# One flat instruction order up to the first expert tile, in a cross-attention and mixture-of-experts kernel

## The edit

The instruction streams of TensorE, ScalarE, VectorE and GpSimd are written as one flat order each up to the first expert tile, and the order is another one. In particular:

- The context loads of sequences 4 to 7 are issued when the first gather of best rows has landed; expert b - 1's weights are issued when the gather of sequence b has landed.
- The third best-row gather is followed by the fourth and only then by a split of the shared weights.
- The expert choice stands on VectorE before shared_hid(4), and the rank count on TensorE after shared_up(5, 1), before shared_up(6, ...).
- The high and low parts of wd, wu and wg are interleaved with each other and with the last shared_silu and shared_hid pieces. The first tile waits for high parts first, and for low parts ahead of its products with them.
- The first rows' transpose stands before shared_down(0), where it stood behind it.

```diff
-            for b in range(1, B):
+            for b in range(1, 4):
+                load_ctx(b)
+
+            sp.wait_ge(best_landed[0], 16)
+            for b in range(4, B):
                 load_ctx(b)
...
-            with sp.Fori(0, E) as e:
...
+            for b in range(1, B):
+                sp.wait_ge(best_landed[b % 2], 16 * (b // 2 + 1))
+                load_expert(b - 1)
+                if b == B - 1:
+                    load_expert(b)
...
             gather_best(2)
+            gather_best(3)
             split_shared(0)
-            gather_best(3)
+            gather_best(4)
             split_shared(1)
-            gather_best(4)
...
+                    if first:
+                        pe.wait_ge(hi_ready, E)
...
+                        if first and m == DC:
+                            pe.wait_ge(split, E)
...
             pe.wait_ge(sh_hid_ready, 4)
             shared_up(5, 1)
-            second_half_up(SC)
-
-            pe.wait_ge(picked_ready, 1)
...
+            pe.wait_ge(x2_ready, 8)
+            count_ranks()
+            pe.wait_ge(sh_hid_ready, 5)
+            pe.wait_ge(hn_split, 8)
+            shared_up(6, 1)
...
+            pe.wait_ge(sh_silu_ready, 11)
+            rows_transpose(0, 0, 0)
             shared_down(0)
+            shared_down(1)
             pe.wait_ge(rows_ready, 1)
...
-            pe.wait_ge(gate_up_split, 2 * E)
-            pe.wait_ge(wd_split, E)
             up(0, at)
...
             shared_hid(3)
+            pick_experts()
             shared_hid(4)
             shared_hid(5)
...
+            shared_hid(10)
+            low_down(0)
+            low_down(1)
+            low_up(0)
+            low_down(2)
+            low_up(1)
+            shared_hid(11)
+            low_down(3)
+            rest_of_rowsT(0)
...
```

More of the change, by code:

```diff
@@ L893, in _ @@
-            pe.wait_ge(picked_ready, 1)
-            pe.wait_ge(consts_ready, N_CONST)
-            rank = bank(F1, L, E * B).rearrange("p (e b) -> p e b", e=E)
-            mm(rank, earlier_t[:, :], picked[:, :, :], start=True, stop=False)
-            for s in range(1, B):
-                mm(rank[:, :, s:B], ones_t[:, :], picked[:, :, 0:B - s], start=False, stop=s == B - 1)
-            for b in range(B):
-                last = mm(bank(M0, L, E), ones_t[:, :], picked[:, :, b], start=b == 0, stop=b == B - 1)
@@ L921, in shared_down, with row_table @@
+            def row_table():
+                for n in range(K * B):
+                    if n % B == 0:
+                        pe.wait_ge(hot2_ready, n // B + 1)
+                    last = mm(bank(M1, P, 2 * TILES), row_hot[:, n, :], tile_code[:, n, :, :], start=n == 0,
+                              stop=n == K * B - 1)
+                last.then_inc(table_ps, 1)
+            def shared_down(b):
                 for c, (c0, w) in enumerate(SCH):
@@ L940, in up @@
             def up(i, at):
+                first = isinstance(i, int) and i == 0
                 pe.wait_ge(xgT_hi_sb, i + 1)
-                for bnk, w_hi, w_lo, ready in ((G_BANK, wg_hi, wg_lo, gate_up_ps), (U_BANK, wu_hi, wu_lo, up_ps)):
+                for bnk, w_hi, w_lo, ready, hi_ready, split in ((G_BANK, wg_hi, wg_lo, gate_up_ps, gate_hi_ready, gate_split),
+                                                                (U_BANK, wu_hi, wu_lo, up_ps, up_hi_ready, up_split)):
+                    if first:
+                        pe.wait_ge(hi_ready, E)
                     parts = [(x_part, w_part, dc) for x_part, w_part in ((xgT_hi, w_hi), (xgT_hi, w_lo), (xgT_lo, w_hi))
@@ L972, in down @@
                 last.then_inc(down_ps, 1)
+            pe.wait_ge(consts_ready, 1)
+            pe.wait_ge(wq_landed, 16)
+            tokens_transpose(0)
+            transpose_square(M0, wq_sb)
+            tokens_transpose(1)
+            ctx_transpose(0, 0)
+            queries(0, 0)
+            ctx_transpose(0, 1)
+            queries(0, 1)
+            queries(1, 0)
+            scores(0)
+            queries(1, 1)
+            transpose_small()
+            pe.wait_ge(q_sb, 4)
+            tokens_transpose(2)
@@ new lines, in _ @@
+            pe.wait_ge(w_T, 3)
+            ctx_transpose(1, 1)
+            pe.wait_ge(best_at_ready, 1)
+            ctx_transpose(1, 0)
+            transpose_square(M1, wc_sb)
+            pe.wait_ge(kvT_sb[1], 2)
+            ctx_transpose(2, 1)
+            scores(1)
+            queries(2, 0)
+            best_transpose(0)
+            pe.wait_ge(kvT_sb[1], 3)
+            ctx_transpose(3, 1)
+            pe.wait_ge(best_at_ready, 2)
+            ctx_transpose(2, 0)
+            keys_values(0)
@@ new lines, in _ @@
+            scores(2)
+            logits(0, 0)
+            queries(2, 1)
+            pe.wait_ge(best_at_ready, 3)
+            ctx_transpose(3, 0)
+            best_transpose(1)
+            pe.wait_ge(kvT_sb[1], 4)
+            ctx_transpose(4, 1)
+            pe.wait_ge(q_sb, 6)
+            logits(0, 1)
+            scores(3)
+            keys_values(1)
+            probs_transpose(0, 0)
+            pe.wait_ge(kvT_sb[1], 5)
+            ctx_transpose(5, 1)
+            pe.wait_ge(kv_sb, 2)
@@ new lines, in _ @@
+            best_transpose(2)
+            probs_transpose(0, 1)
+            pe.wait_ge(probsT_sb[0], 1)
+            logits(1, 0)
+            pe.wait_ge(best_at_ready, 4)
+            ctx_transpose(4, 0)
+            pe.wait_ge(w_T, 4)
+            attend(0, 0)
+            pe.wait_ge(probsT_sb[1], 1)
+            logits(1, 1)
+            attend(0, 1)
+            keys_values(2)
+            scores(4)
+            probs_transpose(1, 0)
+            pe.wait_ge(kv_sb, 3)
+            attended_transpose(0)
@@ new lines, in _ @@
+            probs_transpose(1, 1)
+            pe.wait_ge(probsT_sb[0], 2)
+            logits(2, 0)
+            attend(1, 0)
+            pe.wait_ge(best_at_ready, 5)
+            ctx_transpose(5, 0)
+            heads_transpose(0)
+            pe.wait_ge(probsT_sb[1], 2)
+            logits(2, 1)
+            attend(1, 1)
+            pe.wait_ge(headsT_sb, 1)
+            best_transpose(3)
+            pe.wait_ge(kvT_sb[1], 6)
+            project(0)
+            keys_values(3)
+            scores(5)
@@ new lines, in _ @@
+            probs_transpose(2, 1)
+            probs_transpose(2, 0)
+            pe.wait_ge(kv_sb, 4)
+            attended_transpose(1)
+            pe.wait_ge(best_at_ready, 6)
+            ctx_transpose(6, 0)
+            pe.wait_ge(probsT_sb[1], 3)
+            logits(3, 1)
+            heads_transpose(1)
+            pe.wait_ge(probsT_sb[0], 3)
+            logits(3, 0)
+            pe.wait_ge(headsT_sb, 2)
+            normed_transpose(0)
+            attend(2, 1)
+            attend(2, 0)
@@ new lines, in _ @@
+            pe.wait_ge(hnT_sb, 1)
+            best_transpose(4)
+            pe.wait_ge(x2_ready, 1)
+            project(1)
+            keys_values(4)
+            probs_transpose(3, 1)
+            pe.wait_ge(avT_sb, 3)
+            gate(0)
+            pe.wait_ge(kv_sb, 5)
+            attended_transpose(2)
+            probs_transpose(3, 0)
+            pe.wait_ge(probsT_sb[1], 4)
+            logits(4, 1)
+            pe.wait_ge(x2_ready, 2)
+            ctx_transpose(6, 1)
+            heads_transpose(2)
@@ new lines, in _ @@
+            pe.wait_ge(probsT_sb[0], 4)
+            logits(4, 0)
+            pe.wait_ge(headsT_sb, 3)
+            normed_transpose(1)
+            attend(3, 0)
+            attend(3, 1)
+            pe.wait_ge(hnT_sb, 2)
+            best_transpose(5)
+            scores(6)
+            keys_values(5)
+            probs_transpose(4, 1)
+            probs_transpose(4, 0)
+            pe.wait_ge(kv_sb, 6)
+            attended_transpose(3)
+            gate(1)
+            project(2)
+            pe.wait_ge(best_at_ready, 7)
@@ new lines, in _ @@
+            ctx_transpose(7, 0)
+            pe.wait_ge(probsT_sb[0], 5)
+            logits(5, 0)
+            pe.wait_ge(probsT_sb[1], 5)
+            logits(5, 1)
+            heads_transpose(3)
+            pe.wait_ge(x2_ready, 3)
+            ctx_transpose(7, 1)
+            attend(4, 1)
+            attend(4, 0)
+            pe.wait_ge(headsT_sb, 4)
+            normed_transpose(2)
+            scores(7)
+            pe.wait_ge(hnT_sb, 3)
+            best_transpose(6)
+            project(3)
@@ new lines, in _ @@
+            keys_values(6)
+            probs_transpose(5, 1)
+            pe.wait_ge(avT_sb, 5)
+            gate(2)
+            probs_transpose(5, 0)
+            pe.wait_ge(kv_sb, 7)
+            attended_transpose(4)
+            pe.wait_ge(probsT_sb[1], 6)
+            logits(6, 1)
+            heads_transpose(4)
+            pe.wait_ge(probsT_sb[0], 6)
+            logits(6, 0)
+            pe.wait_ge(headsT_sb, 5)
+            normed_transpose(3)
+            attend(5, 0)
+            attend(5, 1)
@@ new lines, in _ @@
+            pe.wait_ge(hnT_sb, 4)
+            best_transpose(7)
```

(325 more changed lines are left out.)

566 lines of the change are left out of this document (106 added, 460 removed).

## What the kernel has to compute

```python
qp = einsum('bld,ed->ble', layernorm(x), Wq)
idx = argmax(einsum('bld,bmd->blm', qp, ctx), -1)
mem = take_along_axis(ctx, idx[..., None], 1)          # the picked rows
mk, mv = split(mem @ Wkv.T, 2)
x = x + (softmax(qh @ mk.T * scale) @ mv) @ Wc.T
h = layernorm(x)
topw, topi = top_k(softmax(h @ gate_w.T), 2)           # then normalised
y = sum over e of wdense[:, e] * ((silu(h @ wg[e]) * (h @ wu[e])) @ wd[e])
x = x + y + (silu(h @ swg) * (h @ swu)) @ swd
```

## The kernel as it stood

| | us |
|---|---|
| median time | 260.27 |
| profiled execution, its own time | 258.26 |
| its span in the trace | 256.1 |
| TensorE busy in the span | 224.4 |
| TensorE idle, waiting for `picked` (just before 124) | 1.4 |
| VectorE idle before the last two shared_hid pieces (136.06 and 138.49) | 1.37 and 1.80 |
| first expert tile starts on TensorE (L948) | 162.02 |
| last expert tile ends, about | 239 |

### Its profile

The page is one execution under the profiler, slowest core; times in us unless marked ns, Lnnn a source line. Parts: engine busy times, 40 slices in busy tenths (PEclk is TensorE's granted clock), DMA queues, the critical chain, the costliest instruction groups (busy, mean ns, idle before and its releaser), DMA issues.

```text
span 256.1 us, 4564 instructions
## 1 busy us (share of the span) xinstructions
PE 224.4 (88%) x1478; PEld 181.6 (71%) x1479; DVE 159.8 (62%) x349; ACT 117.2 (46%) x213; POOL 115.8 (45%) x127
## 2 busy tenths in 40 slices
PE   0895999999999998999799999999999999999200
PEld 0873666667657756797787666799999999999100
DVE  6542587878988873334884999555555555554344
ACT  2451167567565689416335940233433333333232
POOL 3161168143615233480007999636555655323342
PEclk9999899999999999999799999999999999999755
DMA  6999999950010000010002000202122133200094
GB/s 183 270 251 310 343 343 338 335 162 3 18 36 22 18 20 0 18 40 0 0 3 63 0 20 0 61 23 78 59 73 83 57 78 61 58 15 0 9 289 132
DMA packets 18929, 24.78 MB, mean 97 GB/s; under 512 B 2271, under 2 KB 16127, under 8 KB 18912
## 3 DMA queue, kind: packets, MB, share of 16 engines
q1 hardware_dynamic: 16512, 19.04, 24.8%
q0 software_dynamic: 2400, 5.51, 7.6%
HBM read 20.87 MB, written 4.59 MB: 99 GB/s over the span
## 4 chain that ended last, share of the span: by engine, by line
PE 78%; DMA 9%; DVE 4%; issue 2%; ACT 2%; SPq 2%; POOL 2%; ACTq 0%; DVEq 0%; POOLq 0%
PE ps L948 16%; PE ps L532 15%; PE ps L663 10%; PE ps L922 9%; PE ps L969 9%; PE ps L602 6%; PE ps L577 3%; DMA kv_room<-in_ctx,best_at 3%; DMA x_all<-in_x 3%; PE ps L618 3%; PE ps L638 2%; DMA wg_sb<-expert_rows 2%; PE ps L591 2%; PE ps L593 1%; PE ps L651 1%
## 5 line engine op out<-in xcount | busy, mean ns | idle before, releaser
L505 POOL DMA_INDIRECT expert_rows<-y_sb,put_at x21 | 21.2, 1008 | 36.8 <-DVE y_sb L1493 36.8
L498 POOL DMA_INDIRECT ctx_sb<-normed_tokens,get_at x9 | 30.0, 3332 | 2.7 <-PE ps L532 1.8
L1013 ACT ACTIVATE attn_both<-ps 112x896 f32<-112x896 f32 (+2 forms) x22 | 16.9, 781 | 16.4 <-PE ps L532 16.3
L1477 DVE TENSOR_TENSOR hid<-ps,g_silu 128x352 f32<-128x352 f32 x21 | 11.0, 524 | 20.8 <-PE ps L948 20.8
L922 PE MATMUL ps<-swd_sb,ctx_sb 128*112 128x256 f32 (+1 forms) x96 | 23.6, 392 | 0.0
L498 POOL DMA_INDIRECT xg<-normed_tokens,get_at x12 | 11.8, 979 | 23.7 <-DVE get_at L1470 20.4
L1324 DVE TENSOR_REDUCE logit_max<-ps 112x8 f32<-112x896 f32 x16 | 17.4, 1089 | 6.7 <-PE ps L602 6.7
L922 PEld LDWEIGHTS ps<-swd_sb,ctx_sb 128*112 128x112 f32 (+1 forms) x96 | 15.7, 176 | 7.4 <-issue 4.8
L1013 ACT ACTIVATE hidT_hi<-ps 128x384 fp32r<-128x384 f32 x21 | 10.3, 492 | 22.0 <-PE ps L532 22.0
L1215 ACT ACTIVATE g_silu<-ps 128x352 f32<-128x352 f32 x21 | 9.8, 464 | 22.6 <-PE ps L948 22.6
L1325 DVE TENSOR_TENSOR attn_both<-ps,logit_max 112x896 f32<-112x896 f32 x16 | 17.5, 1091 | 0.5
(11 more groups left out here) (180 smaller groups left out, 577.1 us busy)
## 6 DMA issues: line engine op xcount, KB each, us to landing
wg_sb<-in_L_ffn_wg SPq DMA_DIRECT2D x8, 352.0 KB, 6.0
wu_sb<-in_L_ffn_wu SPq DMA_DIRECT2D x8, 352.0 KB, 6.2
ctx_sb<-in_ctx SPq DMA_DIRECT2D x8, 256.0 KB
wd_sb<-in_L_ffn_wd SPq DMA_DIRECT2D x8, 256.0 KB, 6.3
wg_sb<-expert_rows SPq DMA_DIRECT2D x8, 224.0 KB, 4.6
ctx_sb<-in_ctx SPq DMA_DIRECT2D x8, 119.0 KB
normed_tokens<-xn SPq DMA_DIRECT2D x8, 112.0 KB, 1.8
out<-xn SPq DMA_DIRECT2D x8, 112.0 KB, 2.1
```

Source lines behind the costliest of these rows:

```text
L498: pool.indirect_dma_start(out=xg[i % XRING], out_offset=None, in_=xn_dram[:, :], in_offset=bass.IndirectOffsetOnAxis(ap=get_at[:, i:i + 1] ...
L505: pool.indirect_dma_start(out=y_dram[:, :], out_offset=bass.IndirectOffsetOnAxis(ap=put_at[:, i:i + 1], axis=0), in_=y_sb[i % RING][:, :], ...
L1013: return nc.scalar.activation(dst, src, ACT.Copy)
```

## Forecast, written ahead of the run

TensorE was taken to bound the kernel from 24 us to the last expert tile, with only losses up to 162 us winnable. The terms 3.5 + 1.5 + 1 = 6 us gave 254.3 us, between 250.0 and 259.5.

## Measured

The kernel now needs 4.1% less time.

| | before | after |
|---|---|---|
| median time, us | 259.87 (4 runs, 258.37 to 260.47) | 249.21 (4 runs, 248.10 to 249.47) |
| profiled execution, its own time, us | 258.26 | 249.11 |
| its span in the trace, us | 256.1 | 247.2 |
| first expert tile starts on TensorE, us | 162.02 | 153.35 |

The ratio of the times is 0.959, with a 95% interval of 0.954 to 0.964: the changed kernel is 4.1% faster, 10.7 us by the medians. One more run of the kernel before (258.37 us) is counted here, so its median is a little lower than in the table ahead. The two profiled executions differ by 9.2 us, since the one of before was among the quicker ones of its kernel. Of the 8.9 us between the spans, 8.67 lie ahead of the first expert tile (162.02 less 153.35); the tiles and the tail take the same time in both to 0.3 us.

The account below looks back on a forecast made before the run.

Parts of the forecast that it names:

- The gather: At the start: holding back late loads removes TensorE's 2.80 us idleness and 1.7 us slow-clock cost; about 3.5 us won.
- The experts' choice: Behind the gates: the earlier choice wins half of 2.9 us (1.4 idle, 1.5 slow clock), 1.5 us.
- The low parts: From 139 to 161.5 us: low parts started in VectorE's pauses, plus the earlier choice, win 1 us.
- The attention order: In the attention part: reordering wins 0 us, since TensorE is busy there throughout.
- The way to the other side: Ahead of shared_down: early low parts slow the first tile's gather, TensorE stands 10 us, 264 us; slower by over 0.5%: 0.10.

## Review

### Why the prediction was wrong

The kernel was forecast at 254.3 us, 250.0 to 259.5, and took 249.21: the direction was right, the gain was 10.7 us where 6.0 were expected, and the time fell just below the range. The main cause of the gain is that TensorE no longer waits for the first gather of best rows, since the context loads behind it are held back until it has landed. With that part alone the kernel before went from 258.95 to 253.47 us, and with the loads issued all at once in the changed kernel the time rose from 249.21 to 253.88. The second cause is the expert choice ahead of two shared_hid pieces: alone 2.4 us, and 2.7 us when it was put back in the changed kernel; its stage in the trace shows 3.2 us both times. Both together in the kernel before gave 8.0 of the 10.7 us.

- **The gather, counted at 3.5 us.** The mechanism was right: the gather takes under 3 us for 7.35, the 2.80 us of idleness go, and the granted clock behind them is 1.00 for 0.72. The size was somewhat small. The 2.80 us of wait and 1.7 us of slow clock, 4.5 in all, were discounted to 3.5 with no row behind it. In the kernel before with paced loads alone the lead was 4.2 us from the third sequence on; with the loads unpaced in the changed kernel 3.7 us were lost. The medians gave 5.5 and 4.7 us; what they have beyond the traces stays open. The 342 GB/s that the prediction names beside the gather are those of 24 to 30 us, behind it; from 17 to 24 us, while it was under way, the queues moved 288 GB/s.
- **The experts' choice, counted at 1.5 us, half of 2.9.** This is the step that failed. It was argued that TensorE also has less work ahead of `picked`, so that half of the wait would stay. None of it stayed. In the changed kernel VectorE begins the choice at 109.98 us, right behind the gates; its last instruction, at 112.74 us, takes 0.46 us, and TensorE, busy with three shared_up pieces for 3.74 us, asks for the result only at 113.69 us. With this part alone in the kernel before, TensorE has four pieces ahead, again waits for nothing, and the stage from the last projection to the first tile takes 3.21 us less. In the kernel before the choice had to wait for two shared_hid pieces, and those for TensorE's products, so it began only at 119.72 us, 5.6 us behind the gates. TensorE's wait for it, in the kernel before and in the changed kernel with the late choice put back:

```profile
122.96 0.24 PE L896 MATMUL ps<-picked,earlier_t 112*112 112x64 bf16 x1 [1.41 <-DVE picked L1422]
...
117.52 0.24 PE L683 MATMUL ps<-picked,earlier_t 112*112 112x64 bf16 x1 [1.46 <-DVE picked L1439]
```

The sum of 2.9 us also left out the rank products: 1.09 us before (122.96 to 124.05), for 0.80 when nothing has to be waited for. Little of that is clock, since behind the same wait at full clock they took 0.99 us.

- **The low parts, counted at 1 us.** This did not come. shared_down with the rows' transpose ahead of it takes 23.67 us for 23.64. TensorE was the engine that held the first tile there, and the trace of the kernel before already has VectorE waiting for it, 0.52 us ahead of its last add; in the changed kernel VectorE is idle there for 0.86 us:

```profile
162.06 0.42 DVE L1497 TENSOR_TENSOR x_all<-ps,x_all 112x256 f32<-112x256 f32 x1 [0.52 <-PE ps L922]
...
153.39 0.42 DVE L1513 TENSOR_TENSOR x_all<-ps,x_all 112x256 f32<-112x256 f32 x1 [0.86 <-PE ps L701]
```

Of two engines that end a stage together only one need be the limit.

- **The attention order, counted at 0 because TensorE is busy there throughout.** It is not quite: the waits of 0.98 and 0.42 us between 99 and 104 us went away, and the new wait of 1.35 us at the third gather came. With the paced loads and the earlier choice in the kernel before, and all else in the old order, the first tile started at 154.25 us for 153.35, so the rest of the change is worth some 0.9 us there, 1.2 us in the span and about 2.5 us by the ratios. The traces point to the attention order: six more shared_up products (1.24 us) are done by the end of the gates, which come 0.36 us later, and shared_down takes the same time in both. No kernel with the attention order alone was run.
- **The way to the other side, a gather for the first tile held up for 10 us.** It did not happen. The gathers of rows in the changed kernel, from its timeline, and below them VectorE's first low part:

```profile
124.88 1.08 POOL L509 DMA_INDIRECT xg<-normed_tokens,get_at  x1 [14.45 <-DVE get_at L1488]
...
128.77 0.95 POOL L509 DMA_INDIRECT ctx_sb<-normed_tokens,get_at  x1 [0.30 <-issue]
```

```profile
127.89 1.87 DVE L1517 TENSOR_TENSOR wd_lo<-wd_sb,wd_hi 128x768 fp32r<-128x768 f32 x2
```

The first gather is out at 124.88 us, 3 us ahead of the first low part at 127.89, because two shared_hid pieces still stand between. What would have happened the other way round was not run.

The size of the whole was missed because two of four terms were lowered by a guess and a third was set to nothing, while only the smallest of the counted ones was too large. Read from the traces at the first tile, 4.2 us for the gather, 3.2 for the choice, 0.9 for the attention order and nothing for the low parts make 8.3 of the 8.67 us.

### What to carry to other kernels

When a gather in the chain waits behind bulk loads that nobody needs yet, one wait ahead of those loads, on the gather's own landing, can be enough (5.5 to 6.0 of 258 us here); holding all later loads as well brought nothing here. When a wait of TensorE is followed by a slow-clock stretch, price the two together, and do not halve the price without a row that says which half remains. When work is moved ahead in one engine's stream, compare the moment its result is ready (113.2 us here) with the moment it is asked for (113.69). Where two engines end a stage together, ask which of them waited for the other before counting a gain from relieving one.

### What the runs showed of the hardware

The clock does not answer a wait the same way each time. Four executions waited about as long for the picked experts. Behind 1.41 us the kernel before ran 36 products in 8.97 us, the slowest of them 375 ns apart (the pair at 124.79 us took 0.75 us; 448 columns in that time are the lower level, 1.2 GHz), with a granted clock of 0.50 from 124 to 127 us. The kernels with all loads paced and with only the first hold of the loads had the same wait, 1.41 us, and ran the 36 products in 7.50 and 7.49 us at a granted clock of 1.00. Behind 1.46 us in the changed kernel with the late choice the clock fell, though only after the rank products. Behind the 1.35 us at the third gather of the changed kernel it did not. The waits of about 3 us for the first gather were followed by 0.72, 0.76 and 0.79 (24 to 30 us) in all three traces that had one. The Trainium skill, "TensorE: Matmul & The Clock Gate", Part 1: The HAM clock gate, says of the slow products at a kernel's start that their number varies between runs of the same kernel. What the traces here show is a like variation in the middle, between kernels that do the same work behind equal waits.

The times spread too. The two kernels with neither of the two waits spread least, 248.10 to 249.47 and 250.18 to 251.29 us; those with one or both of them spread 1.7 to 3.4 us (the earlier choice alone 255.38 to 257.09, the kernel before 256.65 to 260.02 and 257.84 to 260.63). The mean granted clock of each run explains this in part. In the changed kernel with the loads unpaced it orders the runs: 252.05 us at 0.970, 253.52 at 0.962, 254.25 at 0.961, 254.96 at 0.955. In the kernel before it does not: 257.84 us at 0.955, 258.44 at 0.960. That the spread comes from the clock behind the waits is not shown.

A gather of 112 rows took some 7.4 us beside bulk loads at 288 GB/s and at most 2.9 us with few (38 GB/s from 17 to 20 us), although it has a queue of its own. The Trainium skill, "DMA: Bandwidth & Descriptors", Queues, rings and completion order, says that each DMA engine takes turns between its queues packet by packet. No run here shows the turns themselves; a separate queue did not spare the gather the delay.

The GpSimd gather that took 13.00 us before, at 138.88 us, began just as VectorE's low parts did, and the one behind it took 10.17 us. Every kernel with the old order of the low parts has such a pair, 12.30 to 13.00 and 10.17 to 10.18 us. In the changed kernel the gather at 128.77 us ran inside two such subtractions and took 0.95 us, so these subtractions alone do not hold a gather up; but with the late choice put back the gather at 137.39 us took 10.56 us. In none of the traces did TensorE wait for these gathers. What holds them up in one order and not in the other was not settled.
